# Context and exponential keys as fp16 pairs, the context's maximum spread by a transpose, and the cross-attention tail moved onto the key banks one turn later

### Which function is being tuned?

```python
x = x + attn(layernorm(x), Wq, Wk, Wv, Wo)          # causal, 32 heads of 32, rotary
x = x + xattn(layernorm(x), ctx, ctx, Wq, Wk, Wv, Wo, bo, g)
x = x + ffn(layernorm(x), ...)                      # int8 codes, SwiGLU, I = 512

def xattn(q, k, v, Wq, Wk, Wv, Wo, bo, g):          # DIM 128, 8 heads of 64, n = 1024
    qh = softmax(Wq @ q, over d) * 64 ** -0.5
    kh = softmax(Wk @ k, over n)
    vh = Wv @ v
    context = einsum('bhdn,bhen->bhde', kh, vh)
    out = Wo @ einsum('bhde,bhdn->bhen', context, qh) + bo
    return out / norm(out, axis=channels) * g * sqrt(128)
```

### What does the change do?

In the first phase the context of each batch is loaded, its largest magnitude found (VectorE, then one TensorE transpose of the column of maxima broadcast to a square, then VectorE), scaled by a power of two and split into an fp16 high and low half, which go to DRAM with two scales. The second phase loads these halves one turn earlier than before. The key projection, and the product of context and keys, become three fp16 products each; the exponential keys are split by a ScalarE cast and a GpSimd subtraction. Query transposes 3 to 7, `heads`, `attended`, `squares` and `row_norms` go one turn later, the last three on the banks of the key projection; the feed-forward goes one turn later too. The orders of all engines are changed in both phases.

```diff
+            def ctx_high(b):                          # ScalarE, phase 1
+                act.wait_ge(s_cup, b + 1)
+                nc.scalar.activation(cx_all[:, 0:E], cx[:, :], ACT.Identity, scale=cup[:, 0:1]).then_inc(s_chi, 1)
+            def ctx_max(b):                           # VectorE, phase 1
+                dve.wait_ge(s_cx, 16 * (b + 1))
+                nc.vector.tensor_reduce(cmax[:, :], cx[:, :], AX.X, ALU.max, apply_absolute_value=True).then_inc(s_cmax, 1)
+            def ctx_all(b):
+                dve.wait_ge(s_spread, b + 1)
+                nc.vector.tensor_reduce(call[:, :], acc[3][:, NN * P:NN * P + P], AX.X, ALU.max).then_inc(s_call, 1)
+            def ctx_low(b):
+                dve.wait_ge(s_chi, b + 1)
+                nc.vector.scalar_tensor_tensor(cx_all[:, E:2 * E], cx[:, :], cup[:, 0:1], cx_all[:, 0:E], ALU.mult,
+                                               ALU.subtract).then_inc(s_clo, 1)
+            def spread_max(b):                        # TensorE, phase 1
+                pe.wait_ge(s_cmax, b + 1)
+                nc.tensor.transpose(acc[3][:, NN * P:NN * P + P], cmax[:, 0:1].to_broadcast([P, P]), id32[:, :]).then_inc(s_spread, 1)
...
             def load_ctx(kb):                         # DMA, phase 2
-                if counts(4 * kb):
-                    sp.wait_ge(S["k_full"], 4 * kb)
+                if counts(kb):
+                    sp.wait_ge(S["kinv_ready"], kb)
+                    sp.sem_inc(S["passed_sp"], 1)
+                    sp.wait_ge(S["cxt_full"], 2 * kb)
                 sp.sem_inc(S["passed_sp"], 1)
-                sp.dma_start(cx[:, :], rows(d["ctx"], kb)).then_inc(S["cx_loaded"], 16)
+                sp.dma_start(cx_all[:, :], rows(cx_dram, kb)).then_inc(S["cx_loaded"], 16)
...
+            def key_low(b, s):                        # GpSimd
+                pool.wait_ge(S["kt_high"], 8 * b + s + 1)
+                nc.gpsimd.tensor_tensor(kxl[:, r, :], kext[:, r, :], kxh[:, r, :], ALU.subtract).then_inc(S["kt_low"], 1)
+            def key_high(b, s):                       # ScalarE
+                act.wait_ge(S["kt_out"], 8 * b + s + 1)
+                nc.scalar.copy(kxh[:, s % KRING, :], kext[:, s % KRING, :]).then_inc(S["kt_high"], 1)
+            def key_bias(b, j):                       # VectorE
+                nc.vector.tensor_scalar(kbias[:, j:j + 1], kneg[:, j:j + 1], kscale, K_UP, ALU.mult, ALU.add).then_inc(S["k_max"], 1)
...
             def key_project(b, j):                    # TensorE
                 for h in range(2):
-                    last = nc.tensor.matmul(bk[:, h, :], wk[:, j * P:(j + 1) * P], cx[:, h * BANK:(h + 1) * BANK],
-                                            start=True, stop=True)
+                    half = slice(h * BANK, (h + 1) * BANK)
+                    nc.tensor.matmul(bk[:, h, :], wk_hi[:, cols], cx_hi[:, half], start=True, stop=False)
+                    nc.tensor.matmul(bk[:, h, :], wk_lo[:, cols], cx_hi[:, half], start=False, stop=False)
+                    last = nc.tensor.matmul(bk[:, h, :], wk_hi[:, cols], cx_lo[:, half], start=False, stop=True)
             def context_transpose(b, g):
-                for s in range(4 * g, 4 * g + 4):
-                    last = nc.tensor.transpose(b_kt[:, (s % 4) * P:(s % 4 + 1) * P], cx[:, s * P:(s + 1) * P], id32[:, :])
+                for s in range(NS):
+                    last = nc.tensor.transpose(b_kt16[:, s, :], (cx_hi, cx_lo)[g][:, s * P:(s + 1) * P], idh[:, :])
             def key_context(b, s):
-                pe.wait_ge(S["kt_out"], 8 * b + s + 1)
-                nc.tensor.matmul(ba[:, :], cxt[:, s, :], kext[:, s % KRING, :], start=(s == 0), stop=(s == NS - 1)).then_inc(S["a_full"], 1)
+                pe.wait_ge(S["kt_high"], 8 * b + s + 1)
+                nc.tensor.matmul(ba[:, :], cxt[:, 0, s, :], kxh[:, r, :], start=(s == 0), stop=False)
+                nc.tensor.matmul(ba[:, :], cxt[:, 1, s, :], kxh[:, r, :], start=False, stop=False)
+                pe.wait_ge(S["kt_low"], 8 * b + s + 1)
+                nc.tensor.matmul(ba[:, :], cxt[:, 0, s, :], kxl[:, r, :], start=False, stop=(s == NS - 1)).then_inc(S["a_full"], 1)
...
-        tail = bt
+        tail = [bk[:, h, :] for h in range(2)]
...
             def attended(b, h):
                 if h == 0:
                     pe.wait_ge(S["g_out"], b + 1)
-                    pe.wait_ge(S["kt_out"], 8 * b + 8)
-                    if k:
-                        pe.wait_ge(S["cxt_out"], 2 * b + 4)
+                    if not last_one(b):
+                        pe.wait_ge(S["k_exp"], 4 * b + 8)
```

More of the change, by code:

```diff
@@ L37 @@
 V_DOWN = 2.0 ** -20
+C_UP = 2.0 ** 14
+K_UP = 14.0 * float(np.log(2.0))
+CXW = 2 * E + 4
 P_LEAST = 2.0 ** -100
@@ L69, in phase_attention @@
     xn2_dram = shared["xn2_dram"] = nc.dram_tensor("xn2_dram", (batches, P, 2 * E), FP16, kind="Internal").ap()
+    cx_dram = shared["cx_dram"] = nc.dram_tensor("cx_dram", (batches, P, CXW), FP16, kind="Internal").ap()
     ctx = ExitStack()
@@ L138, in _ @@
                     sp.dma_start(dst[:, :], d[src]).then_inc(s_const, 16)
-                for dst, src in (("wk", "xwk_t"), ("bo", "bo"), ("gain", "g")):
+                for dst, src in (("bo", "bo"), ("gain", "g")):
                     sp.dma_start(shared[dst][:, :], d[src]).then_inc(s_vec, 16)
@@ L253, in phase_attention @@
         xres = sb("xres", [P, E])
+        cx = sb("cx_in", [P, E])
+        cx_all = sb("cx_out", [P, CXW], FP16)
+        cdown = cx_all[:, 2 * E:2 * E + 2].bitcast(FP32)
+        kscale = cx_all[:, 2 * E + 2:CXW].bitcast(FP32)
+        cmax = sb("cmax", [P, 1])
+        call = sb("cmax_all", [P, 1])
+        cpow = sb("cpow", [P, 1])
+        cup = sb("cup", [P, 1])
         x1 = sb("x1", [P, E])
@@ L322, in phase_attention @@
         s_x1 = sem("x1_ready")
+        s_cx = sem("ctx_loaded")
+        s_spread = sem("ctx_max_spread")
+        s_cmax = sem("ctx_max")
+        s_call = sem("ctx_max_all")
+        s_cpow = sem("ctx_power")
+        s_cdown = sem("ctx_down")
+        s_cup = sem("ctx_up")
+        s_chi = sem("ctx_high")
+        s_clo = sem("ctx_low")
+        s_cst = sem("ctx_stored")
         s_ord2 = sem("ln2_order")
@@ L367, in store_xn2, with load_ctx, store_ctx @@
                 sp.dma_start(xn2_dram[bass.ds(g, 1), :, :].rearrange("o p e -> (o p) e"), xn2_all[:, :]).then_inc(s_x2st, 16)
+            def load_ctx(b):
+                if counts(b):
+                    sp.wait_ge(s_clo, b)
+                sp.sem_inc(s_passed_sp, 1)
+                sp.dma_start(cx[:, :], d["ctx"][bass.ds(b, 1), :, :].rearrange("o p e -> (o p) e")).then_inc(s_cx, 16)
+            def store_ctx(b):
+                sp.wait_ge(s_cdown, 2 * b + 2)
+                sp.sem_inc(s_passed_sp, 1)
+                sp.wait_ge(s_clo, b + 1)
+                sp.sem_inc(s_passed_sp, 1)
+                sp.dma_start(cx_dram[bass.ds(b, 1), :, :].rearrange("o p e -> (o p) e"), cx_all[:, :]).then_inc(s_cst, 16)
             def store(e):
@@ L381, in run @@
                     store_xn2(g)
+                if ln:
+                    load_ctx(i + 1)
+                if front:
+                    store_ctx(i)
                 if back:
@@ L386, in _ @@
             sp.wait_ge(s_store, 16 * batches)
+            sp.sem_inc(s_passed_sp, 1)
+            sp.wait_ge(s_cst, 16 * batches)
             sp.sem_inc(s_passed_sp, 1)
@@ L523, in run @@
                     exps(c, 3)
+                    exps(c, 4)
+                    exps(c, 5)
                 if back:
@@ L694, in run @@
                     masked_max(c, 2)
+                    masked_max(c, 3)
+                if post:
+                    ln2_statistics(g)
+                if front:
+                    ctx_power(i)
                 if post:
@@ L716, in run @@
                 if soft:
-                    invert_sums(c, 2)
+                    masked_max(c, 7)
+                if front:
+                    ctx_down(i)
+                    rope_q(i, 0)
+                    ctx_up(i)
+                    rope_q(i, 1)
+                if back:
+                    at_low(e, 0)
+                if soft:
+                    invert_sums(c, 4)
+                    invert_sums(c, 5)
+                    invert_sums(c, 6)
+                if front:
+                    ctx_low(i)
+                if back:
+                    at_low(e, 1)
                 if post:
                     ln2_rows(g)
+                if ln:
+                    ln_statistics(i + 1)
+                    ln_moments(i + 1)
                 if soft:
-                    invert_sums(c, 3)
+                    invert_sums(c, 7)
+                if front:
+                    rope_k(i)
                 if ln:
                     ln_scale(i + 1)
[L724 to L729, removed]
-                    ln_rows(i + 1)
[L731 to L742, removed]
+                    ln_rows(i + 1)
                 if back:
                     residual(e, 0)
```

(169 more changed lines are left out.)

457 lines of the change are left out of this document (235 added, 222 removed).

### Where does the old version spend its time?

One profiled execution on the slowest core, in us unless ns is written; L12 is line 12 of the kernel. 1 busy time (PEld: TensorE's weight loads), 2 busy tenths in 40 slices (PEclk: granted clock), 3 DMA queues, 4 the chain that ended last, 5 costly groups with the idle time before them and its releaser, 6 DMA issues.

```text
span 2828.4 us, 50158 instructions
## 1 busy us (share of the span) xinstructions
PE 2611.0 (92%) x15249; PEld 1457.6 (52%) x15312; DVE 2009.0 (71%) x3905; ACT 1684.8 (60%) x4214; POOL 1104.8 (39%) x907
## 2 busy tenths in 40 slices
PE   0999999999999999967999999999999999999994
PEld 0455555555555555533555555555555555555552
DVE  6766666666666666633878787878777777778784
ACT  1656555555556665534676666666666666675753
POOL 0334434444444444421434353434343434444442
PEclk9999999999999999988999999999999999999997
DMA  4011111111111111114011010101011111111110
GB/s 173 31 53 59 59 59 59 59 59 52 52 51 59 59 59 59 49 64 160 35 48 53 36 59 30 59 30 59 35 54 37 52 37 52 37 52 37 52 45 15
DMA packets 45028, 155.04 MB, mean 55 GB/s; under 512 B 5312, under 2 KB 6592, under 8 KB 44992
## 3 DMA queue, kind: packets, MB, share of 16 engines
q1 hardware_dynamic: 44992, 154.59, 14.8%
HBM read 104.24 MB, written 50.33 MB: 55 GB/s over the span
## 4 chain that ended last, share of the span: by engine, by line
PE 39%; DMA 4%; issue 4%; POOL 4%; DVE 2%; ACT 1%; SPq 0%; POOLq 0%; DVEq 0%; ACTq 0%
PE bt L1697 7%; PE bk L1610 7%; PE ba L1657 5%; DMA cx<-ctx 4%; PE bt L1647 4%; PE bt L1634 3%; PE bt L1704 2%; POOL rnorm L1122 2%; PE ba L1679 2%; PE bu L1679 2%; PE bq L1602 2%; PE bq L1600 2%; PE bq L1601 2%; PE bt L1728 1%; POOL xs L1116 1%
## 5 line engine op out<-in xcount | busy, mean ns | idle before, releaser
L409 POOL TENSOR_TENSOR prob<-prob,rsum 128x512 f32<-128x512 f32 x256 | 277.1, 1095 | 657.3 <-DVE rsum L580 657.3
L462 ACT ACTIVATE prob<-prob,negmax 128x128 f32<-128x128 f32 x1024 | 396.2, 390 | 34.3 <-DVE negmax L576 33.2
L1105 POOL TENSOR_TENSOR qe<-qe,qinv 128x512 f32<-128x512 f32 x256 | 266.6, 1044 | 257.3 <-DVE qinv L1363 256.8
L1369 DVE TENSOR_REDUCE kneg<-bk 128x1 f32<-128x1024 f32 x128 | 156.1, 1219 | 225.4 <-PE bk L1610 225.4
L1179 ACT COPY kext<-bt 128x512 f32<-128x512 f32 x256 | 147.8, 577 | 202.3 <-PE bt L1647 199.3
L1122 POOL TENSOR_TENSOR rnorm<-ssq,x_minus_half 128x8 f32<-128x8 f32 x32 | 52.8, 1649 | 537.6 <-DVE ssq L1470 537.6
L470 ACT COPY probt<-scores 128x512 f32<-128x512 f32 x256 | 144.5, 591 | 194.2 <-PE scores L830 194.2
L1657 PE MATMUL ba<-kext,cxt 128*128 128x512 f32 x512 | 257.5, 595 | 0.0
L1610 PE MATMUL bk<-cx,x_wk 128*128 128x512 f32 x512 | 248.5, 608 | 8.0 <-ACT kexp L1172 8.0
L1697 PE MATMUL bt<-qet,gm 128*128 128x512 f32 x512 | 233.7, 599 | 0.0
L1184 ACT ACTIVATE qe<-qe,x_scale_q 128x512 f32<-128x512 f32 x256 | 182.2, 724 | 68.4 <-DVE qe L1352 64.4
(11 more groups left out here) (187 smaller groups left out, 6060.8 us busy)
## 6 DMA issues: line engine op xcount, KB each, us to landing
xa<-x SPq DMA_DIRECT2D x32, 512.0 KB, 3.7
xres<-x SPq DMA_DIRECT2D x32, 512.0 KB, 4.7
x_dram<-x SPq DMA_DIRECT2D x32, 512.0 KB, 2.9
xn_dram<-xn_all SPq DMA_DIRECT2D x32, 512.0 KB, 2.6
x_xn<-xn_dram SPq DMA_DIRECT2D x32, 512.0 KB, 3.2
cx<-ctx SPq DMA_DIRECT2D x32, 512.0 KB, 5.0
x_res<-x_dram SPq DMA_DIRECT2D x32, 512.0 KB, 5.7
out<-y SPq DMA_DIRECT2D x32, 512.0 KB, 2.6
```

The source lines that it names most:

```text
L409: nc.gpsimd.tensor_tensor(prob[:, k], prob[:, k], rsum[:, k].unsqueeze(2).to_broadcast([P, NG, P]), ALU.mult).then_inc(s_norm, 1)
L462: last = nc.scalar.activation(prob[:, k, g, :], prob[:, k, g, :], ACT.Exp, bias=negmax[:, k, g:g + 1], accum_out=psums[:, k, g:g + 1])
L1105: nc.gpsimd.tensor_tensor(e, e, qinv[:, r, :].unsqueeze(2).to_broadcast([P, XH, XD]), ALU.mult).then_inc(S["q_norm"], 1)
```

### What were the times without the change?

| What | Value |
|---|---|
| time, median of 3 runs | 2,824.94 us |
| the profiled execution's own time | 2,830.53 us |
| span of the profile | 2,828.4 us |
| TensorE busy | 2,611.0 us (92%) |
| VectorE busy | 2,009.0 us (71%) |
| ScalarE busy | 1,684.8 us (60%) |
| GpSimd busy | 1,104.8 us (39%) |
| one GpSimd product 128x512 fp32 in the second phase (L1105) | 1,044 ns |
| one ScalarE copy 128x512 fp32 (L1179) | 577 ns |
| one VectorE maximum over 128x1024 fp32 (L1369) | 1,219 ns |
| one ScalarE cast 128x1024 fp32 to fp16 (L513) | 1,046 ns |
| the same VectorE operation 128x1024, at L635 and at L665 | 836 ns, 1,589 ns |

### What was predicted before the run?

TensorE was taken to bound the second phase, busy 1,309 of 1,380 us. Terms of -110 - 15 + 5 + 5 + 10 + 2 gave about -103 us, so 2,722 us, range 2,675 to 2,775.

### What happened to the run time?

New time over old: 0.9767, so faster.

| What | Before | After |
|---|---|---|
| time, median | 2,824.78 us (4 runs) | 2,758.23 us (2,755.00 to 2,762.47, 4 runs) |
| ratio, with 95% interval | | 0.9767 [0.9749, 0.9785] |
| profiled execution, its span | 2,830.53, 2,828.4 us | 2,762.47, 2,760.7 us |
| TensorE busy | 2,611.0 us | 2,533.1 us |
| VectorE busy | 2,009.0 us | 2,193.2 us |

The account below looks back on a forecast made before the run.

Parts of the forecast that it names:

- Sixteen products a batch, 0.21 us cheaper each, about 110 us: Key projection and context-keys product, eight each a batch: three fp16 products replace fp32, 0.65 for 0.86 us, over 32 batches.
- Freed waits worth 30 us, of which new ones take half: 15 us of gain: Second phase, TensorE: earlier context load and later row norms free 30 us of waiting; new waits may take half.
- ScalarE 34 of 41 us, VectorE 35 of 41, so both keep pace: Second-phase turn: ScalarE gains eight copies (4.6 us), GpSimd eight subtractions (8.4 us); TensorE's savings count if others keep pace.
- The way to the other side: Key copy, cast, GpSimd subtraction chain makes TensorE wait over 4 us every turn, both phases: about 2,860 us; slower 0.06.
- First phase 10 us slower, start 2 us, filling and draining 10 us: Costs: first-phase transposes 5 us, mostly hidden VectorE and ScalarE work 5; extra weights at start 2; longer pipeline 10.
- The sum: Whole kernel: -110 - 15 + 5 + 5 + 10 + 2, about -103 us.
- The likeliest time: Whole kernel: predicted 2,722 us, with chances 0.92 faster, 0.02 within 0.2%, 0.06 slower.
- the range: Whole kernel: predicted time between 2,675 and 2,775 us.

### Why was the prediction right in direction, and which of its steps missed?

The main cause of the measured gain of 66.6 us is that the products of the key projection and of context and keys cost TensorE 10.55 us a turn instead of 13.93. With a fourth product added to each, which restores the old cost, the kernel took 2,798.02 us, 40 us more. The main cause that the gain is not larger is GpSimd's new work, the subtractions for the low halves of the keys. With them cut to an eighth of their columns, and TensorE's work the same, the kernel took 2,668.13 us, 90 us less than the change as made. VectorE instructions that TensorE waits for ran long beside GpSimd; that this is how GpSimd's work costs time fits the traces, but no run separates it from GpSimd's own time.

- **Sixteen products a batch, 0.21 us cheaper each, about 110 us.** The size was right: 3.38 us a turn, 108 us over 32 batches. That TensorE's queue alone sets the time was not right. A turn runs in a cycle: TensorE from the first code transposes to the row norms, then VectorE, GpSimd and ScalarE from the row norms to the codes, then the code transposes of the next turn. Work that TensorE does behind the row norms runs beside that chain. With one of the three products of context and keys left out the time stayed at 2,759.57 us; with a fourth product added it rose by 40 us of the 104 us added. With the heads moved ahead of the first code transposes, out of that cycle, turns at full clock fell by 0.77 us, and the time to 2,743.19 us.
- **Freed waits worth 30 us, of which new ones take half: 15 us of gain.** This step failed, in its second half. The old waits went whole, 1.51 us a turn, but new ones of 2.22 us came: 1.19 for the first codes, 0.60 for the exponentials of the keys, 0.43 for the second codes. The net is 0.7 us a turn lost, 22 us over 31 turns, where 15 us were to be won.
- **ScalarE 34 of 41 us, VectorE 35 of 41, so both keep pace.** This condition failed. The busy sums were close (VectorE is busy 87% of the second phase), but busy sums do not show the order. The chain to the codes has the normalised rows `xb` (1.64 us, 0.81 before the change) and the first clip of the codes (1.69 us, 1.36 before) in a row. These two grew by 1.16 us, near the wait of 1.19 us; that the wait is made of just these was not shown. In the run with the short subtractions both took their times alone, 0.81 and 0.42 us, so the clip was shorter there than before the change, and a part of the 90 us is no cost of the change.
- **The way to the other side** named VectorE slowed beside a busier GpSimd, and priced it at over 4 us of waiting in every turn of both phases, for a time of 2,860 us. That sum was off: 4 us in 64 turns are 256 us, which on top of 2,722 makes about 2,980, and 2,860 fits one phase alone. In the second phase GpSimd's subtractions came to 3.0 us a turn, waits and clock together (44.37 against 41.38 us with them cut), less than the 4.9 us that the cheaper products and the old waits freed. In the first phase no such wait came.
- **The granted clock was in no term.** In 13 of 31 turns the clock fell to half over a part of the down projection: 1.68 us each, 22 us in all. With TensorE's wait of 0.42 us ahead of the second code transposes filled by two spare matmuls, the slow turns went and the kernel took 2,737.97 us, 20 us less.
- **First phase 10 us slower, start 2 us, filling and draining 10 us.** The first of these had the wrong sign. The first phase became 7.7 us faster: a turn takes 35.96 us for 36.22, as TensorE's wait of 0.23 us a turn for the rotated queries and keys is gone (6.4 us in 28 turns before, 1.1 us in 2 after), and the added work of VectorE and ScalarE is hidden. The start cost nothing; filling and draining cost 7.4 us.

The sum expected 103 us less, and the traces have 68. The second phase fell short by 58 us (67 for 125): 37 by the waits, 22 by the clock and 5 because the loop has 31 turns and not 32, less some 6 us that came in its first turn, which was long before (50.7 us, now 43.0). The first phase, the start and the ends were 23 us better than expected. The likeliest time, 2,722 us, was 36 us too low; the range held the result, in part because the first phase and the ends came out better than expected while the second phase came out worse.

What stays open: by which rule the turns with the half clock are chosen (every second or third turn in one kernel, five in a run of eight in another), and how much of the 90 us is GpSimd's own time rather than VectorE's slowness. The one trial meant to part the two, with one subtraction moved behind the first smoothing, made `xb` short (0.81 us) but held TensorE up by 0.62 us elsewhere and made the first clip longer (2.01 us), and the time stayed at 2,760.90 us.

### What carries over to other kernels?

Where a change moves elementwise work onto GpSimd, list the VectorE instructions that will run beside it and that another engine waits for; price those at their slow time, not only GpSimd at its own, and look which of them ran beside GpSimd already. And before time is counted for work taken from the busiest engine, find the chain over the other engines that leads from one of its instructions to an earlier place in its next turn: what is taken away beside that chain comes back as waiting.

### What did the runs show of the hardware?

VectorE's `TENSOR_SCALAR` over 512 or 1,024 columns from SBUF to SBUF ended 0.28 us after the end of the GpSimd instruction that was running when it began, in three cases: the first clip at 2028.32 us after a smoothing that ended at 2028.04, the clip of the gated values at 2044.65 after a subtraction that ended at 2044.37, and, in the kernel with one subtraction moved, the first clip at 2024.53 after a smoothing that ended at 2024.25. The normalised rows, 0.81 us alone, ended 0.54 us after the subtraction beside them. The length was thus set by what was left of the other's: the clip of the codes took 0.42 us alone and 2.01 us beside GpSimd. `TENSOR_SCALAR` on a single column (`kbias`) took 0.21 us with GpSimd busy or idle. Sums by `TENSOR_REDUCE` over 512 columns in SBUF (`qsum`) took 0.68 us, and maxima over 1,024 columns in PSUM 1.22 us, with GpSimd busy or idle. The Trainium skill, "SBUF — State Buffer", section "Who interferes with whom", says that a VectorE copy, cast or `tensor_scalar` in a two-port mode shares a port pair with GpSimd, that whichever issues first holds it for its whole instruction while the other fully blocks, and that `tensor_reduce` does not contend on this chip; the traces agree in these numbers, as far as recorded ends go: the 0.28 us behind GpSimd's end is less than the 0.42 us that the clip takes alone.

A wait of TensorE of only 0.43 us, with sixteen one-column matmuls behind it, went ahead of the half clock; the wait of 1.19 us elsewhere in the turn did not bring it, since the half clock went when the short one alone was filled. Whether the one-column matmuls have a part in it was not tried.
